# Depthwise convolution accumulated in PSUM, attention keys in tiles of 128 with the peak carried in a rotated channel, and two-bank routing, in a four-layer hybrid kernel

## The chip, the cores and the metric

The kernel runs on one core of one Trainium2 chip. The metric is the device time of one execution in microseconds (us), median of several runs. Tokens and images are all on this core; nothing is shared with another.

## The reference, cut to what matters

The input is x, 8 images of 56 x 56 tokens with 128 channels, float32. Four layers follow one another.

```
# layer 0: deformable convolution block
xp   = x @ w_in + b_in                                  # projected image
h    = gelu(batchnorm(depthwise_conv3x3(x) + dw_b))     # features
off, mask = h @ w_off + b_off, softmax9(h @ w_msk + b_msk)
y    = sum over 9 points of mask * bilinear(xp, off), per group of 32 channels
x    = x + gamma1 * layer_norm(y @ w_out + b_out)
x    = x + gamma2 * layer_norm(gelu(x @ w_fc1) @ w_fc2)
# layer 1: group norm, 3x3 convolution, product with W, added to x
# layer 2: tokens t; a linear attention term; then 64 experts, each of
#          which pools the 8 tokens that gate highest and adds to them
# layer 3:
u = layer_norm(t)
t = t + softmax(u @ u.T) @ u                            # 3136 x 3136 per image
u = layer_norm(t)
t = t + sum over the best 2 of 8 experts of p_e * (u @ W_e + b_e)
```

The softmax of layer 3 needs a number subtracted from each query's row. Both kernels take the query's own squared length, which is the score of the query against itself ("the peak").

## The kernel before, in words

**Tiles and images.** Layer 0 runs over 196 tiles of 128 tokens. The layers after it ("rest" in the code) need a whole image (3136 tokens), cut into 28 rows of 112 tokens (`TT` = 112, `IT` = 28), four of which make a chunk (`CH` = 4, `CT` = 448 tokens, `CHUNKS` = 7).

**Five interleaved threads per engine.** Every engine has one program, woven from generators: `feeds` (image n's depthwise convolution and projection into `patch_table`), `fronts` (offsets, gather indices and corner weights of a tile), `backs` (the rest of layer 0 for a tile whose patches have been gathered), `rest` (layers 1 to 3 of an image up to attention) and `routes` (the top-2 experts of layer 3, one chunk behind attention). Each `yield` gives a due time in planned units; `weave` writes the steps of one engine in order of due time. The times are a plan for the order alone: an engine works strictly in that order and waits on semaphores. The plan has 45.3 units per gather tile (`PERIOD`). An image has 24.5 tiles, 1110 units.

**The gathers.** POOL issues, per tile, 36 indirect DMAs (L552) of 128 rows into `got`, which has two buffers: the gathers of tile t + 2 wait for `sampled` of tile t, which DVE raises after L1233 (product with the corner weights, which lie in PSUM) and L1235 (sum over points and corners).

**Feeds.** Per image, DVE runs nine taps over the whole image, 3136 elements in each of 128 partitions: L1147 writes `wide` and eight times L1145 reads the shifted image from `rows`, multiplies by the tap and adds `wide`. ACT then makes the features in one instruction (L917). The plan gives a tap 11 units (3.4 in image 0). ACT and PE meanwhile make 28 tiles of the patch table per image, through banks 0 to 3.

**Scatter stage of rest.** Per chunk: PE spreads the experts' results to tokens, DVE adds them (L1274) and takes statistics, ACT makes the reciprocal root (L966, L968), DVE writes the normed rows to `val` (L1268, 112 tokens by 28 rows by 129 columns, the last one all ones). PE turns them (L562), ACT squares them (L1066, into `ksb`) and casts them to float16 (`uhi`, L1067), DVE writes the remainder to `ulo` (L1382), PE sums the squares with a column of ones (L839), and ACT copies the result to row 0 of `peak`, bfloat16 (L1070).

**Attention of rest.** For each of 7 query chunks, 28 key tiles of 112 are steps. `score(n, g)` makes three float16 matmuls of 448 columns (hi x hi, hi x lo, lo x hi, L691) and a fourth, bfloat16, that subtracts `peak` (L693), into one of three banks, `bank[g % 3]`. ACT takes the exponential into `E` (L1077, four slots). `mix(n, g)` makes four float32 products of 129 columns with `val[:, t]` (L702), accumulated in banks 3 and 4 over the 28 steps. PE's order is `mix(g)`, `score(g + 3)`. At the end of a chunk ACT copies the sums to `mixed` (L1085). The plan gives a chunk 66 units.

**Routing.** A chunk's route starts when its `mixed` is there and takes 62 units in the plan. PE makes eight expert products of 512 columns (L886), all into bank 5; DVE adds each with four instructions (L1446). The product i + 1 waits for `expert_read` of i.

## Time and profile before

| what | us |
|---|---|
| median of 3 runs | 10382.57 (10376.82 to 10396.78) |
| the profiled execution's own time | 10379.42 |
| its span | 10377.6 |
| PE, DVE, ACT, POOL busy | 6483.5 (62%), 6150.8 (59%), 2658.6 (26%), 6840.6 (66%) |
| mean granted clock of TensorE | 0.768 of full |

A busy time is that of one engine over the whole span. As stages differ in what limits them, the shares in it say little by themselves; the chain of waits and the views of single stretches say more. POOL is idle from 9600 us on, in the last image's layers 1 to 3.

### The profile page before, as it was taken

What the parts mean: (1) busy time and instruction counts of PE and PEld (TensorE: products, weight loads), DVE (VectorE), ACT (ScalarE), POOL (GpSimd) and SP (SyncE); (2) the same over time, 40 slices, a digit from 0 to 9 for tenths busy, and PEclk for the clock granted to TensorE, in tenths of its full rate; (3) what the DMA queues carried; (4) which work ended last, traced back from release to release, by engine and by line L of the source; (5) the groups of instructions that cost most, each with busy time, mean ns of one, the idle gap of its engine ahead of it and who ended that gap; (6) DMA issues with size and microseconds to landing.
All of it is one profiled execution on the core that took longest, in us unless ns stands there. A gap on an engine that the chain in (4) does not pass through costs nothing.

```text
span 10377.6 us, 109901 instructions
## 1 busy us (share of the span) xinstructions
PE 6483.5 (62%) x37220; PEld 4661.8 (45%) x37220; DVE 6150.8 (59%) x14211; ACT 2658.6 (26%) x6227; POOL 6840.6 (66%) x7064
## 2 busy tenths in 40 slices
PE   4444344785558745675567744686558745686688
PEld 3333222563346523564336622564336623464366
DVE  5555556656755666566655666666665566556323
ACT  3232211322222212222222212232223212222122
POOL 5777777766777577766777677766777677765000
PEclk6656566896779866797778967797769967797889
DMA  4333325212342125212242124211252124311300
GB/s 140 107 120 113 106 71 179 58 52 66 102 135 57 48 71 173 64 52 67 75 161 57 50 69 158 78 53 51 77 174 58 48 70 138 98 55 46 107 32 5
DMA packets 551227, 893.16 MB, mean 86 GB/s; under 512 B 147056, under 2 KB 275312, under 8 KB 548604
## 3 DMA queue, kind: packets, MB, share of 16 engines
q0 software_dynamic: 225792, 462.87, 15.9%
q1 hardware_dynamic: 324872, 423.25, 12.1%
q8 instruction: 296, 4.85, 0.2%
q14 instruction: 267, 2.19, 0.1%
HBM read 788.29 MB, written 97.26 MB: 85 GB/s over the span
## 4 chain that ended last, share of the span: by engine, by line
POOL 43%; PE 20%; DVE 18%; issue 15%; ACT 3%; DMA 1%; SPq 0%; DVEq 0%; POOLq 0%; ACTq 0%
POOL got L552 43%; PE bank L702 6%; DVE samp L1235 6%; DVE got L1233 4%; PE bank L691 4%; PE bank L886 3%; DVE xt L1446 2%; PE bank L632 2%; PE bank L693 1%; PE bank L562 1%; PE back_bank L616 1%; DMA ring<-in_e_w 0%; DVE st L1258 0%; ACT wide L1077 0%; ACT hT L957 0%
## 5 line engine op out<-in xcount | busy, mean ns | idle before, releaser
L552 POOL DMA_INDIRECT got<-patch_table,idx x7056 | 6835.4, 969 | 2734.9 <-issue 2131.1
L702 PE MATMUL bank<-rows,wide 112*112 112x129 f32 x12544 | 1750.5, 285 | 202.4 <-ACT wide L1077 200.2
L702 PEld LDWEIGHTS bank<-rows,wide 112*112 112x112 f32 x12544 | 1636.5, 185 | 518.0 <-ACT wide L1077 287.4
L1235 DVE TENSOR_REDUCE samp<-got 128x128 f32<-128x4608 f32 x196 | 1550.4, 7910 | 6.8
L1233 DVE TENSOR_TENSOR got<-got,front_bank 128x4608 f32<-128x4608 f32 x196 | 969.7, 4947 | 709.9 <-DMA got<-patch_table,idx 708.6
L691 PE MATMUL bank<-flat 128*112 128x448 f16 x4704 | 1198.1, 364 | 11.9 <-DVE flat L1382 9.6
L1077 ACT ACTIVATE wide<-bank 112x448 f32<-112x448 f32 x1568 | 810.0, 540 | 1259.3 <-PE bank L693 1256.3
L1446 DVE SCALAR_TENSOR_TENSOR xt<-bank,share,xt 112x128 f32<-112x128 f32 x1792 | 627.6, 350 | 700.4 <-PE bank L886 652.6
L886 PE MATMUL bank<-c_r_w,u4T 128*112 128x512 f32 x896 | 578.6, 732 | 482.7 <-DVE xt L1446 321.5
L580 PE MATMUL front_bank<-c_w_om,featT 128*128 128x108 f32 x392 | 113.4, 383 | 943.4 <-issue 600.0
L691 PEld LDWEIGHTS bank<-flat 128*112 128x112 f16 x4704 | 604.9, 135 | 121.4 <-issue 29.1
L1250 DVE TENSOR_TENSOR y<-back_bank,c_b_fc 128x128 f32<-128x128 f32 x196 | 57.1, 291 | 900.8 <-PE back_bank L622 900.3
L693 PE MATMUL bank<-peak,minus 128*112 128x448 bf16 x1568 | 566.4, 361 | 0.0
L580 PEld LDWEIGHTS front_bank<-c_w_om,featT 128*128 128x128 f32 x392 | 87.8, 263 | 1030.2 <-issue 1023.8
L948 ACT COPY sampT<-back_bank 128x128 f32<-128x128 f32 x196 | 51.4, 262 | 1707.4 <-PE back_bank L605 1707.4
L886 PEld LDWEIGHTS bank<-c_r_w,u4T 128*112 128x112 f32 x896 | 155.5, 203 | 641.5 <-DVE xt L1446 457.2
L632 PE MATMUL bank<-rows,fused 128*128 128x448 f32 x1008 | 423.2, 577 | 4.9 <-DVE rows L1308 4.9
L605 PE MATMUL back_bank<-c_ident,samp 128*128 128x128 f32 x196 | 77.6, 396 | 554.0 <-DVE samp L1235 553.9
L593 PE MATMUL bank<-c_w_in,flat 128*128 128x128 f32 x1792 | 353.3, 360 | 75.8 <-ACT hb L902 60.1
L593 PEld LDWEIGHTS bank<-c_w_in,flat 128*128 128x128 f32 x1792 | 313.7, 263 | 121.7 <-ACT hb L902 72.7
L616 PE MATMUL back_bank<-x1T,c_w_fc 128*128 128x128 f32 x1568 | 301.3, 352 | 51.3 <-ACT x1T L953 51.3
L622 PE MATMUL back_bank<-c_w_fc,hT 128*128 128x128 f32 x1568 | 272.0, 328 | 86.5 <-ACT hT L957 86.3
(226 smaller groups left out, 9120.3 us busy)
## 6 DMA issues: line engine op xcount, KB each, us to landing
ring<-in_e_w SPq DMA_DIRECT2D x1024, 256.0 KB
got<-patch_table,idx POOLq DMA_INDIRECT x7056
patch_table<-ring SPq DMA_DIRECT2D x224, 256.0 KB, 2.2
rows<-in_xT SPq DMA_DIRECT2D x8, 1822.0 KB, 9.7
features<-sel SPq DMA_DIRECT2D x8, 1568.0 KB, 5.8
featT<-features SPq DMA_DIRECT2D x196, 64.0 KB
xin<-in_x SPq DMA_DIRECT2D x196, 64.0 KB
x_dram<-x SPq DMA_DIRECT2D x196, 64.0 KB
```

The source lines that it names most:

```text
L552: pool.indirect_dma_start(got[:, t % 2, k], None, table, bass.IndirectOffsetOnAxis(ap=idx[:, t % 3, k:k + 1], axis=0))\
L593: nc.tensor.matmul(out[:, k * C:(k + 1) * C], stage[:, i % 4, step:step + P], cst["w_in"][:], start=(k == 0), stop=False, skip_group_check ...
L616: mm = nc.tensor.matmul(back_bank[:, j * P:(j + 1) * P], cst["w_fc1"][:, j * P:(j + 1) * P], x1T[:], start=True, stop=True)
L632: mm = nc.tensor.matmul(bank[j % 2][:, 0:CT], fused[:, k, :], grows[:, r:r + CROWS, k % 3:k % 3 + W], start=(k == 0), stop=(k == 8))
L691: nc.tensor.matmul(bank[g % 3][0:TT, 0:CT], a[:, t * TT:(t + 1) * TT], b[:, j * CT:(j + 1) * CT], start=(a is b), stop=False)
L693: nc.tensor.matmul(bank[g % 3][0:TT, 0:CT], minus1[:], peak[:, j * CT:(j + 1) * CT], start=False, stop=True).then_inc(score_ready.sem, 1)
L702: mm = nc.tensor.matmul(bank[3 + a // 2][0:TT, (a % 2) * V1:(a % 2 + 1) * V1], E[:, g % 4, a * TT:(a + 1) * TT], val[:, t, :], start=(t == ...
L886: nc.tensor.matmul(bank[5][0:TT, 0:4 * C], u4T[:, a * TT:(a + 1) * TT], cst["r_w"][:, k * 4 * C:(k + 1) * 4 * C], start=True, stop=True)\
L1077: S.activation(E[:, g % 4], bank[g % 3][0:TT, 0:CT], ACT.Exp).then_inc(E_ready.sem, 1)
L1233: V.tensor_tensor(v, v, w, ALU.mult).then_inc(weighted, 1)
L1235: V.tensor_reduce(samp[:].rearrange("p (g c) -> p g c", g=GROUPS), got[:, s].rearrange("p (g k) (q c) -> p g c (k q)", g=GROUPS, q=4), AX. ...
L1446: ins = V.scalar_tensor_tensor(x, bank[5][0:TT, e * C:(e + 1) * C], share[:, a, 4 * k + e:4 * k + e + 1], x, ALU.mult, ALU.add)
```

## The change

1. Feeds, images 1 to 7: the depthwise convolution is made in 7 chunks of 8 image rows. The accumulator of a chunk is 448 columns of PSUM bank 4 or 5; nine taps (one `tensor_scalar`, eight `scalar_tensor_tensor`) read the image from SBUF and accumulate in the bank, then ACT copies it to `wide`. A tap has 1.6 units in the plan. Image 0 keeps the old form.
2. Attention: keys in 25 tiles of 128 (the last has 64), `KT` = 25. `val` is laid out 128 tokens by 25 tiles, so DVE writes the normed rows to `un`, and SP copies them to `val` by DMA inside SBUF, 49 pieces per image.
3. The peak: PE multiplies the turned rows by an orthogonal matrix (Hadamard over the root of 128). The rows have mean zero, so channel 0 of the result is zero. The query side `uq` then gets the peak in channel 0, the key side `uhi` gets -1 there, and the three remaining matmuls of a score subtract the peak by themselves. The fourth is gone, and `peak` and `minus1` with it.
4. Scores use two banks instead of three, and routing uses bank 5 and the freed bank 2 in turn: expert product i waits for `expert_read` of i - 2 and is made one place earlier.
5. The plan: a chunk of attention has 71 units instead of 66. In `backs`, ACT's copy of `x1T` (19.5 to 19.3), PE's first feed-forward product (20 to 19.4) and ACT's gelu (21.5 to 19.5) move, and the gelu table is loaded by an instruction of its own after the copy.

```diff
-STEPS = CHUNKS * IT
+KT = -(-HW // P)
+STEPS = CHUNKS * KT
-        self.tap = 11.0 if n else 3.4
+        self.tap = 1.6 if n else 3.4
-        self.chunk = 66.0
-        self.step = self.chunk / IT
+        self.chunk = 71.0
+        self.step = self.chunk / KT
...
-        val = rows[0:TT, 0:IT * V1].rearrange("p (a c) -> p a c", a=IT)
+        val = rows[:, 0:KT * V1].rearrange("p (a c) -> p a c", a=KT)
...
+                            u3_ready.wait(sp, n, j + 1)
+                            for a, row, tile, key, count in key_parts(j):
+                                sp.dma_start(val[key:key + count, tile, 0:C], un[row:row + count, j % 2, a, :])\
+                                    .then_inc(val_landed[j % 2].sem, 16)
...
 # PE, score and mix
-                    if g >= 3:
-                        E_ready.wait(pe, n, g - 2)
-                    for a, b in ((uhi, uhi), (uhi, ulo), (ulo, uhi)):
-                        nc.tensor.matmul(bank[g % 3][0:TT, 0:CT], a[:, t * TT:(t + 1) * TT],
-                                         b[:, j * CT:(j + 1) * CT], start=(a is b), stop=False)
-                    nc.tensor.matmul(bank[g % 3][0:TT, 0:CT], minus1[:], peak[:, j * CT:(j + 1) * CT],
-                                     start=False, stop=True).then_inc(score_ready.sem, 1)
+                    out = bank[g % 2][0:k, 0:CT]
+                    if g >= 2:
+                        E_ready.wait(pe, n, g - 1)
+                    for a, b in ((uhi, uq), (uhi, ulo), (ulo, uq)):
+                        mm = nc.tensor.matmul(out, a[:, keys], b[:, j * CT:(j + 1) * CT],
+                                              start=(b is uq and a is uhi), stop=(a is ulo))
+                    mm.then_inc(score_ready.sem, 1)
...
 # PE, scatter stage
+                            u3T_ready.wait(pe, n, j + 1)
+                            nc.tensor.matmul(bank[2 + j % 2][:, 0:CT], cst["hadamard"][:], u2T[:, j % 2],
+                                             start=True, stop=True).then_inc(u3_rotated.sem, 1)
...
 # PE, routing
-                                yield now + 29 + 3.4 * i
+                                yield now + 29 + 3.4 * max(i - 1, 0)
-                                else:
-                                    expert_read.wait(pe, n, j * 2 * CH + i)
-                                nc.tensor.matmul(bank[5][0:TT, 0:4 * C], u4T[:, a * TT:(a + 1) * TT],
+                                elif i >= 2:
+                                    expert_read.wait(pe, n, j * 2 * CH + i - 1)
+                                nc.tensor.matmul(bank[5 - 3 * (i % 2)][0:TT, 0:4 * C], u4T[:, a * TT:(a + 1) * TT],
...
 # ACT, feeds and scatter stage
+                        S.copy(wide[:, j * CT:(j + 1) * CT], bank[4 + j % 2][:, 0:CT]).then_inc(conv_copied, 1)
+                            S.copy(u2T[:, j % 2], bank[2 + j % 2][:, 0:CT]).then_inc(u3T_ready.sem, 1)
+                            S.copy(uq[:, part], bank[2 + j % 2][:, 0:CT]).then_inc(uhi_ready.sem, 1)
+                            S.activation(uhi[:, part], bank[2 + j % 2][:, 0:CT], ACT.Identity,
+                                         bias=cst["minus_first"][:, 0:1]).then_inc(uhi_ready.sem, 1)
+                            if j:
+                                set_peak(n, j - 1)
...
 # DVE, feeds, images 1 to 7
+                                acc = bank[4 + j % 2][:, 0:CT].rearrange("p (h w) -> p h w", w=W)
+                                    if k:
+                                        dve.wait_ge(conv_step, 8 * g + 8 + k)
+                                        ins = V.scalar_tensor_tensor(acc, view, tap, acc, ALU.mult, ALU.add)
+                                    else:
+                                        if g >= 2:
+                                            dve.wait_ge(conv_copied, g - 1)
+                                        ins = V.tensor_scalar(acc, view, tap, None, ALU.mult)
```

## Rows read from the trace of the kernel before

**Rows 1.** The page: the chain that ended last, by engine.
```profile
POOL 43%; PE 20%; DVE 18%; issue 15%; ACT 3%; DMA 1%; SPq 0%; DVEq 0%; POOLq 0%; ACTq 0%
```

**Rows 2.** What POOL waited for, whole run: us in total, times, longest.
```profile
POOL got L552 <- issue: 2131.1, 6991, 0.5
POOL got L552 <- DVE samp L1235: 535.6, 59, 13.4
POOL got L552 <- DMA patch_table<-ring: 66.6, 1, 66.6
```

**Rows 3.** The gathers' line: ns min/median/max, first and last start.
```profile
L552 POOL DMA_INDIRECT got<-patch_table,idx x7056: 938/944/4205, 72.3 to 9575.1; - x196
```

**Rows 4.** Gathers alone up to 1200 us: length, busy us, count, clock.
```profile
0.00:1200.00 1200.00, 890.86 (x778) 0.63 0.37 119
```

**Rows 5.** Timeline of the feeds: start, us, engine, line [idle before].
```profile
292.38 3.47 DVE L1145 SCALAR_TENSOR_TENSOR wide<-rows,c_dw_w,wide 128x3136 f32<-128x3136 f32 x1
...
293.22 3.45 POOL L552 DMA_INDIRECT got<-patch_table,idx  x1 [0.30 <-issue]
...
334.46 4.96 DVE L1233 TENSOR_TENSOR got<-got,front_bank 128x4608 f32<-128x4608 f32 x1 [14.83 <-DMA got<-patch_table,idx]
...
335.72 0.94 POOL L552 DMA_INDIRECT got<-patch_table,idx  x1 [0.30 <-issue]
```

**Rows 6.** POOL's waits in image 0's attention, 1940 to 2520 us.
```profile
POOL got L552 <- DVE samp L1235: 76.6, 8, 13.4
```

**Rows 7.** Line L1382: ns min/median/max.
```profile
L1382 DVE TENSOR_TENSOR flat<-bank,flat x56: 591/617/625, 1833.2 to 9927.4; 128x448 f16<-128x448 f32 x56
```

**Rows 8.** DVE by line, 200 to 1200 us: busy, mean ns | idle before.
```profile
L1145 DVE SCALAR_TENSOR_TENSOR wide<-rows,c_dw_w,wide 128x3136 f32<-128x3136 f32 x50 | 173.8, 3476 | 0.2
L1235 DVE TENSOR_REDUCE samp<-got 128x128 f32<-128x4608 f32 x19 | 150.4, 7917 | 0.7
L1233 DVE TENSOR_TENSOR got<-got,front_bank 128x4608 f32<-128x4608 f32 x19 | 94.1, 4955 | 264.7 <-DMA got<-patch_table,idx 264.7
...
L1147 DVE TENSOR_SCALAR wide<-rows,c_dw_w 128x3136 f32<-128x3136 f32 x6 | 11.1, 1842 | 0.0
```

**Rows 9.** Timeline of one step of attention in the tail.
```profile
9938.08 0.73 PE L691 MATMUL bank<-flat 128*112 128x448 f16 x3
...
9938.65 0.35 PE L693 MATMUL bank<-peak,minus 128*112 128x448 bf16 x1
...
9938.83 1.04 PE L702 MATMUL bank<-rows,wide 112*112 112x129 f32 x8
9939.03 0.54 ACT L1077 ACTIVATE wide<-bank 112x448 f32<-112x448 f32 x1 [1.10 <-PE bank L693]
...
9939.72 0.54 PE L691 MATMUL bank<-flat 128*112 128x448 f16 x2
```

**Rows 10.** Ends of attention chunks on ACT, loaded stage, then tail.
```profile
4397.93 0.65 ACT L1085 COPY mixed<-bank 112x258 f32<-112x258 f32 x2 [4.97 <-PE bank L702]
...
4795.72 0.65 ACT L1085 COPY mixed<-bank 112x258 f32<-112x258 f32 x2 [1.67 <-PE bank L702]
...
9979.29 0.65 ACT L1085 COPY mixed<-bank 112x258 f32<-112x258 f32 x2 [3.62 <-PE bank L702]
...
10327.21 0.65 ACT L1085 COPY mixed<-bank 112x258 f32<-112x258 f32 x2 [2.10 <-PE bank L702]
```

**Rows 11.** Timeline of the scatter stage in the tail, ACT.
```profile
9903.04 0.54 ACT L1066 ACTIVATE ksb<-bank 128x448 f32<-128x448 f32 x1 [2.25 <-PE bank L562]
...
9903.48 0.53 ACT L1067 CAST flat<-bank 128x448 f16<-128x448 f32 x1
...
9908.14 0.54 ACT L1066 ACTIVATE ksb<-bank 128x448 f32<-128x448 f32 x1 [1.84 <-PE bank L562]
```

**Rows 12.** Timeline of the last route's expert products.
```profile
10347.25 1.51 DVE L1446 SCALAR_TENSOR_TENSOR xt<-bank,share,xt 112x128 f32<-112x128 f32 x4 [2.22 <-PE bank L886]
...
10348.82 2.05 PE L886 MATMUL bank<-c_r_w,u4T 128*112 128x512 f32 x2 [1.68 <-DVE xt L1446]
```

More of the change, by code:

```diff
@@ L139, in weights, with key_rows, key_parts, key_pieces @@
         return (self.hidden if i < EXPERTS else self.outs) + self.product * (i % EXPERTS)
+def key_rows(t):
+    return min(P, HW - t * P)
+def key_parts(j):
+    parts = []
+    for a in range(CH):
+        tok, end = (j * CH + a) * TT, (j * CH + a + 1) * TT
+        while tok < end:
+            count = min(end, (tok // P + 1) * P) - tok
+            parts.append((a, tok - (j * CH + a) * TT, tok // P, tok % P, count))
+            tok += count
+    return parts
+def key_pieces(s, j):
+    return sum(len(key_parts(i)) for i in range(s, j, 2))
 def image_view(dram, n):
@@ L398, in images @@
         ones_set = sem("ones_set", 1)
+        val_landed = [sem(f"val_landed{s}", 16 * key_pieces(s, CHUNKS)) for s in range(2)]
         u3_ready = sem("u3_ready", CHUNKS)
         u3_turned = sem("u3_turned", CHUNKS)
-        uhi_ready = sem("uhi_ready", CHUNKS)
+        u3T_ready = sem("u3T_ready", CHUNKS)
+        u3_rotated = sem("u3_rotated", CHUNKS)
+        uhi_ready = sem("uhi_ready", 2 * CHUNKS)
         ulo_ready = sem("ulo_ready", CHUNKS)
@@ L523, in rest @@
                         for j in range(CHUNKS):
+                            yield at.scatter + 9 * j + 4.5
+                            u3_ready.wait(sp, n, j + 1)
+                            for a, row, tile, key, count in key_parts(j):
+                                sp.dma_start(val[key:key + count, tile, 0:C], un[row:row + count, j % 2, a, :])\
+                                    .then_inc(val_landed[j % 2].sem, 16)
+                        for j in range(CHUNKS):
                             yield at.route(j) + 62
@@ L842, in rest @@
                         ones_set.wait(pe, n, 1)
+                        for s in range(2):
+                            val_landed[s].wait(pe, n, 16 * key_pieces(s, CHUNKS))
                         ulo_ready.wait(pe, n, CHUNKS)
                         peak_ready.wait(pe, n, CHUNKS)
-                        for g in range(3):
+                        for g in range(2):
                             score(n, g)
@@ L924, in feeds @@
                         steps += [(at.fill(i + 2.3), copy_out, i) for i in range(POS_TILES)]
+                        if n:
+                            steps += [(at.begin + at.tap * (9 * j + 9.5), copy_conv, j) for j in range(CHUNKS)]
                         steps.append((at.feat, feature, 0))
@@ L972, in copy_u, with set_peak @@
                     S.copy(uT[:, j], bank[3][:, 0:CT]).then_inc(uT_ready.sem, 1)
+                def set_peak(n, j):
+                    norm_ready.wait(act, n, j + 1)
+                    ulo_ready.wait(act, n, j + 1)
+                    S.copy(uq[0:1, j * CT:(j + 1) * CT], bank[4 + j % 2][0:1, 0:CT]).then_inc(peak_ready.sem, 1)
                 def copy_key(n, j):
@@ L1132, in feeds, with taps @@
                     V.tensor_tensor(bn_bias[:], bn_bias[:], cst["bn_b"][:], ALU.add).then_inc(bn_ready, 1)
+                    def taps(k, r, rows):
+                        return (irows[:, r + k // 3:r + k // 3 + rows, k % 3:k % 3 + W], cst["dw_w"][:, k:k + 1])
                     for n in range(N):
                         at = Feed(n)
[L1135 to L1148 removed]
@@ L1547, in lay_out @@
     io["ones"] = np.ones((P, 1), f)
+    turn = np.ones((1, 1), f)
+    while turn.shape[0] < P:
+        turn = np.block([[turn, turn], [turn, -turn]])
+    io["hadamard"] = turn / np.sqrt(np.float32(P))
+    io["minus_first"] = -np.eye(P, 1, dtype=f)
     return {k: np.ascontiguousarray(v) for k, v in io.items()}
```

110 lines of the change are left out of this document (64 added, 46 removed).

## The prediction, made blind

> **What bounds the kernel now.** I read the chain of waits first, then the waits of POOL, then the gathers by stretch, then the two stages that the diff touches.
>
> The chain of waits lies on POOL for 43% of the span and on its issue gaps for much of the 15% called issue [rows 1]; the table has every engine busy for 66% or less. Such a mixture says that stages have different limits. POOL does one thing: 196 tiles of 36 indirect gathers. The gathers' busy time and their issue gaps make 6835.4 + 2131.1 = 8966.5 us, and it waited 535.6 us for DVE's reduction that frees the gather buffer, 66.6 us for the first patch table [rows 2]. The first gather is at 72.3 us, the last at 9575.1 [rows 3]; it ends at 9576.0, and 9576.0 - 72.3 - 8966.5 - 535.6 leaves 1.6 us of small waits. The other 801.6 us are the last image's remaining layers, with no gathers beside them. So the ledger is 72.3 (start) + 8966.5 + 537.2 + 801.6 = 10377.6 us; around the span lie 1.8 us more (10379.4 profiled; the median shown, 10382.6, is 3 us higher, which is noise).
>
> Two of these terms hold something that can go. First, a gather has a median of 944 ns, the longest is 4205 [rows 3]. Up to 1200 us it averages 890.86/778 = 1145 ns [rows 4]; the surplus there is 778 x 0.201 = 156 us, and over the whole run 6835.4 - 7056 x 0.944 = 174 us; the other 18 are small holds all over. The timeline shows what holds them: a gather of 3.45 us begins beside the 3.47 us depthwise tap of L1145, which reads image and accumulator from SBUF; beside L1233 (one operand in SBUF, one in PSUM) a gather takes 0.94 [rows 5]. Second, the waits for the reduction come only in the attention stage: 76.6 us in image 0's [rows 6]; 535.6/7 = 76.5, so each of the seven images that overlap with gathers has the same.
>
> **Depthwise convolution in PSUM (images 1 to 7).** Removed: 7 x (8 taps of 3.48 + 1 of 1.84 us) = 208 us of DVE. Added: 7 images x 7 chunks x 9 = 441 taps of 448 elements. No row is a tap with both accumulator sides in PSUM; the nearest, L1382 with one PSUM and one SBUF input and 448 elements, takes 617 ns [rows 7]. I take 0.64 and 0.05 for the semaphore link, 0.69: 304 us, so DVE works 96 us more. Bounds: an ideal seventh of the old tap, 0.50, and twice the nearest, 1.25. DVE has cover: between 200 and 1200 us it idled 264.7 us before 19 tiles' L1233 for gathers to land, 13.9 us per tile [rows 8]. When a tile shrinks from 1000/19 = 52.6 to 45 us, 7.6 go. A feed takes 140/45.3 = 3.09 tiles of the written order, so 63 taps are 20.4 per tile, 14.1 us, where the old ones took (173.8 + 11.1)/19 = 9.7: 4.4 more. 1.9 us are left, and the double gather buffer forgives DVE a lag of 45 - 12.9 = 32 us (L1233 and L1235 take 4.95 + 7.92 = 12.9 per tile [rows 8]). At 0.78 per tap the cover is gone; at 1.25 DVE would cost 20 tiles x 20.4 x 0.47 = 190 us. Now the gain: with at most one SBUF operand the taps are of the kind beside which gathers ran at 0.94. Of the 156 us I take off 150 (0 if the hold stays, 156 if all of it is this). ACT gets 49 copies of about 0.55 us and is busy for 26% of the span (the table); hidden. If ACT were full, they would cost 27 us.
>
> What the Trainium skill says on both halves can be left out of the sum. "SBUF — State Buffer", Who interferes with whom, says that a Vector instruction with one SBUF input at most, outside the two-port modes, does not contend with GpSimd: by that all 156 us go. "VectorE: DVE Perf Modes", The TRN2 errata, speaks against cutting: a fixed extra per instruction, and a float32 formula of (N+151)/0.96 ns, an estimate of 624 ns for 448 elements; 441 of them are 275 us of DVE against 208, some 30 us less than my 304.
>
> **Attention: 25 key tiles, no peak matmul.** In the tail, where nothing disturbs it, a step is three score matmuls 0.57, peak 0.18, mix 0.89: 1.64 us from 9938.08 to 9939.72 [rows 9]. The mix's time goes by its 129 columns, so 128 keys cost what 112 do (if time went by rows, 1.02). New step 1.46. Per chunk: 28 x 1.64 = 45.9 becomes 25 x 1.46 = 36.5, 9.4 less. The tail's six chunk intervals take (10327.2 - 9979.3)/6 = 58.0 us [rows 10], so 12.1 are routing on PE and new is 48.6.
>
> With two score banks instead of three, score g+2 waits for the exponential of g, as mix g already does. PE never ran past a missing exponential before either, so the ring's third bank mattered little; an exponential lasts 0.54 and starts 0.2 after its score [rows 9], and it has 1.46 us. I allow 3 us in the tail for chunk ends, where ACT copies `mixed` first. Queued behind a late exponential on PE are the mix, the next score, and the transposes of the gather tiles.
>
> Loaded stage: five chunks took 4795.7 - 4397.9 = 397.8 us [rows 10], 79.6 each. By the written order a chunk is 66/45.3 = 1.457 tiles, so a tile took 54.6: 58.0/1.457 = 39.8 of the chunk's own PE work and 14.8 of the rest (the tile's own matmuls, and PE's idle time, most of it behind DVE's 12.9 us on a gather tile). New: a chunk is 71/45.3 = 1.567 tiles; 48.6/1.567 + 14.8 = 45.8 us per tile, against POOL's 36 x (8966.5 - 156)/7056 = 36 x 1.249 = 45.0. Over 497/45.3 = 11 tiles DVE falls behind 9 us, less than the 32 forgiven. Does this arithmetic give today's waits? 10.2 x 9.6 - 32 = 66 against 76.5, so it is 10 low. I leave 10 per image for it (slightly under): 60 us in all remain of 537. The written order gets 35 units longer per image and still ends 55 units (1.2 tiles) before the next load.
>
> **Turn, DMA of values, minus-one channel.** In the tail's scatter stage each chunk is one serial loop over DVE, PE and ACT, 9908.14 - 9903.04 = 5.1 us from one square to the next [rows 11]: root, norm, transposes, square, norm matmul, peak copy. The norm matmul leaves the loop and the rotation, float32 and 448 columns as well, takes its place. Added in the loop: an ACT copy (0.54), and two casts (0.44 apart [rows 11]) that now stand ahead of the next root. +1.4 us x 7 = 10, plus 1 for the last peak: +11 (between 5 and 25). For the seven other images it hides: the order gives a chunk 9 units. SP gets 49 DMAs per image (28 row tiles cut at 24 borders, three of which coincide), ahead of feature loads that have five tiles of lead, 1110 units per image in all to issue them; their landing has a chunk's time or more, and DVE's wait on it is two chunks back. Counted nothing; if each landed in 10 us it would add about 5 us to the tail.
>
> **Routing in two banks.** In the last route eight turns end the kernel, each with PE 2.05 and, while PE idles 1.68, DVE 1.51 [rows 12]: 8 x 3.73 = 29.8 us. Overlapped, they take 2.2 + 8 x 1.57 = 14.8 (DVE bound) to 8 x 2.05 + 1.6 = 18 (PE bound). -13. In the loaded stage DVE waits less, PE's distance behind DVE is 1.9 units as before; no further gain. The gelu table is loaded at the same place as now; zero, and two microseconds per tile either way if ACT's order hurts.
>
> **Sum.** Start 72.3; gathers 8966.5 - 150 = 8816.5; waits 60; tail 801.6 - 63 - 13 + 11 = 736.6; around 1.8. Total 9687 us, 6.7% less than 10379.4. Next in line is POOL's issue rate itself in all stages up to the last gather near 8950.
>
> **Rivals.**
> - *The attention stage still holds POOL.* For: ACT's table loads and ordered waits leave less room with two banks. Against: the ring argument. If the 14.8 us per tile become 19.8: 11 x 5.8 - 32 + 10 = 42 us per image, 293 instead of 60: 9920. Chance 0.17.
> - *The hold on gathers persists with PSUM operands.* 441 taps holding 0.6 us each are 265 us instead of 156: POOL +109 instead of -150, 9946. For: no row is this exact form. Against: L1233 in [rows 5]. Chance 0.06.
> - *Slower: the two-bank score ring does not overlap.* If each step had to wait out score 0.57, 0.3 of handshakes, exponential 0.54 and mix 0.89, it would last 2.3 us. A chunk is then 25 x 2.3 + 12.1 = 69.6, a tile 59.2, waits 7 x (11 x 14.2 - 22) = 939, the tail 7 x (57.5 - 45.9) = 81 longer than 736.6 + 63, 881: 72.3 + 8816.5 + 939 + 881 + 1.8 = 10711. It decides from 2.06 us per step, where the same sum meets today's time. Against: exponentials lie fully beside mixes in [rows 9]. Chance 0.03.
> - *The sum's mechanism holds:* 0.74, own range 9630 to 9790.
>
> A change under 0.2% (21 us) could not be told from none. Faster 0.96, same 0.01, slower 0.03. The range, with the first rival's lower half and the unknown costs: 9625 (no waits left) to 9870.
>
> **What would show it.** Gathers averaging 950 ns before 1200 us; POOL's waits for the reduction well under 200 us; last gather near 8950; score step 1.46 and chunk intervals near 49 in the tail; expert turns under 2.1 us at the end; scatter loop near 6.5. Wrong if taps exceed 0.8 us, or if attention tiles stay over 50 us apart.

## The result, and the profile after

The changed kernel takes 9983.17 us (median of 4 runs, 9978.17 to 9994.31) against 10379.69 (4 runs, 10371.47 to 10396.78) in the same session: a ratio of 0.9617 [0.9601, 0.9634], 397 us less. I had forecast 9687, 692 less, with a range up to 9870. The direction was right, the size was not, and the time lies outside the range.

The profiled execution has a span of 9976.4 us. The same ledger as in the prediction, term by term:

| term | before | forecast | after |
|---|---|---|---|
| start of the gathers | 72.3 | 72.3 | 71.2 |
| gathers and their issue gaps | 8966.5 | 8816.5 | 8803.7 |
| POOL waits for the reduction | 535.6 | 60 | 343.4 |
| from the last gather to the end | 801.6 | 736.6 | 756.6 |

So 283 of the 291 us that are missing are waits of POOL for DVE's reduction, 20 are in the tail, and the gathers gave 13 more than forecast.

The chain by engine, answering [rows 1]: DVE has come up from 18% to 28%. It is named because it ends the waits, not because it is full.

```profile
POOL 31%; DVE 28%; PE 22%; issue 12%; ACT 6%; DMA 1%; SPq 0%; DVEq 0%; ACTq 0%; POOLq 0%
```

What POOL waited for, answering [rows 2] (us in total, times, longest). There are 66 waits where there were 59; it is their sum that fell.

```profile
POOL got L583 <- DVE samp L1314: 343.4, 66, 13.5
```

The gathers' group over the whole run (busy us, mean ns), and the gathers alone up to 1200 us, answering [rows 4] (length, busy us, count, clock). The mean is back at the undisturbed 944 ns, and 904 gathers fit where 778 did.

```profile
L583 POOL DMA_INDIRECT got<-patch_table,idx x7056 | 6675.1, 946 | 2541.7 <-issue 2128.6 <-DVE samp L1314 343.4 <-DMA patch_table<-ring 68.2
...
0.00:1200.00 1200.00, 853.61 (x904) 0.62 0.40 130
```

The tap's group in the same kernel, 200 to 1200 us, and the timeline of taps with gathers beside them, answering [rows 8] and [rows 5]. A tap lasts 0.69 us, and no gather in this stretch exceeds 0.95.

```profile
L1222 DVE SCALAR_TENSOR_TENSOR bank<-rows,c_dw_w,bank 128x448 f32<-128x448 f32 x347 | 238.0, 686 | 9.4
...
400.81 5.04 DVE L1222 SCALAR_TENSOR_TENSOR bank<-rows,c_dw_w,bank 128x448 f32<-128x448 f32 x7
401.02 0.94 POOL L583 DMA_INDIRECT got<-patch_table,idx  x1 [0.31 <-issue]
402.27 0.95 POOL L583 DMA_INDIRECT got<-patch_table,idx  x1 [0.30 <-issue]
```

Attention in the tail, answering [rows 9, 10]. One step is 9696.26 - 9694.82 = 1.44 us, as forecast. But twice in these 4 us PE still waits for an exponential (the brackets with L1138): ACT had copied `mixed`, or made the route's root, first. The group of the `mixed` copies spans six chunks: (9940.7 - 9643.1)/6 = 49.6 us each, where 48.6 was forecast (its last start, 9941.0, is the second copy of the last pair, 0.3 after the first).

```profile
9692.70 0.65 ACT L1146 COPY mixed<-bank 112x258 f32<-112x258 f32 x2 [2.16 <-PE bank L735]
9693.85 1.13 PE L735 MATMUL bank<-rows,wide 128*112 128x129 f32 x8 [0.51 <-ACT wide L1138]
9694.82 0.35 PE L724 MATMUL bank<-uq,flat 128*128 128x448 f16 x1
9696.26 0.35 PE L724 MATMUL bank<-uq,flat 128*128 128x448 f16 x1
9696.27 0.30 ACT L1015 ACTIVATE rs<-mv,c_eps 112x4 f32<-112x4 f32 x1 [2.04 <-DVE mv L1341]
9697.28 1.13 PE L735 MATMUL bank<-rows,wide 128*112 128x129 f32 x8 [0.29 <-ACT wide L1138]
...
L1146 ACT COPY mixed<-bank x14: 374/377/379, 9643.1 to 9941.0; 112x258 f32<-112x258 f32 x14
```

The scatter loop in the tail, answering [rows 11]: 6.15 us from one square to the next here, 5.9 to 7.5 in the loops before it. The mean of the six is 6.3 (the first square is at 9563.38), where the kernel before has 4.8 (9897.55 to 9926.44): 1.45 more, with +1.4 forecast. The 5.1 of [rows 11], from which 6.5 came, is one of its longer loops. And the last route's products, answering [rows 12]: DVE's 32 additions stand back to back in 12.33 us, with 2.21 ahead of them, 14.5 in all (forecast 14.8 to 18, from 29.8).

```profile
9594.85 0.54 ACT L1124 ACTIVATE ksb<-bank 128x448 f32<-128x448 f32 x1 [1.11 <-PE bank L870]
...
9601.00 0.54 ACT L1124 ACTIVATE ksb<-bank 128x448 f32<-128x448 f32 x1 [1.34 <-PE bank L870]
...
9961.01 12.33 DVE L1528 SCALAR_TENSOR_TENSOR xt<-bank,share,xt 112x128 f32<-112x128 f32 x32 [2.21 <-PE bank L925]
```

Now the loaded stage. From the second to the seventh `mixed` of an image, the mean over seven images is 80.8 us per chunk, 79.6 before; by the formula of the prediction a tile takes 80.8/1.567 = 51.6 us where 45.8 was forecast, and the "rest" is 51.6 - 49.6/1.567 = 19.9 us and not 14.8. That is what the first rival had supposed (19.8, waits 293, 9920). Part of what fills it shows in PE's waits for exponentials in five chunks, first after (1887 to 2291 us), then before (2040 to 2438 us):

```profile
PE bank L735 <- ACT wide L1138: 49.9, 25, 7.3
```

```profile
PE bank L702 <- ACT wide L1077: 16.5, 15, 5.7
```

The timeline of a gather tile's part in it, first ACT, then PE. ACT copies `x1T`, loads the gelu table (1.28), makes four gelus (1.14), loads the old table (1.28), and only then makes the next exponential. PE has fc1 (L647) to do and then stands 3.14 us. Of the eight tiles in the five chunks five have this stall of 3.1, two a shorter one (1.4 and 2.3) and one a longer (below); together they are 25.4 of the 49.9 us.

```profile
2120.82 0.27 ACT L1001 COPY x1T<-back_bank 128x128 f32<-128x128 f32 x1 [1.90 <-PE back_bank L643]
2121.11 1.28 ACT L1002 ACT_TABLE_LOAD   x1
2122.40 1.14 ACT L1006 ACTIVATE hT<-back_bank,c_b_fc 128x128 f32<-128x128 f32 x4
2123.56 1.28 ACT L1009 ACT_TABLE_LOAD   x1
2124.85 0.54 ACT L1138 ACTIVATE wide<-bank 64x448 f32<-64x448 f32 x1
...
2121.14 1.16 PE L647 MATMUL back_bank<-x1T,c_w_fc 128*128 128x128 f32 x8 [0.35 <-ACT x1T L1001]
2125.44 2.06 PE L735 MATMUL bank<-rows,wide 64*112 64x129 f32 x8 [3.14 <-ACT wide L1138]
```

The stall costs more than its length. TensorE's granted clock in this trace has two levels, 1.00 (2.4 GHz) and 0.50 (1.2 GHz). It was 1.00 from 2120 to 2124 us, while PE made fc1 and then stood; behind the stall it is 0.50 (2126 to 2132 us), and the mix above takes 2.06 us where it takes 1.04 at full clock. The row of this stretch (length, then busy us and count of PE, PEld, DVE, ACT, POOL, then clock, DMA share, GB/s):

```profile
2126.00:2132.00 6.00, 6.00 (x27) 5.21 (x27) 3.23 (x16) 1.76 (x5) 4.68 (x5) 0.50 0.18 55
```

So the rest can be split, by PE's busy and idle time in the same five chunks of all seven images and in the tail. Before, 9.4 us of the 14.8 per tile are PE's idle time and 5.5 its busy time (clock 0.91 to 0.92 in the loaded stage, 1.00 in the tail); after, 11.9 and 8.0 of the 19.9 (clock 0.86 to 0.87). Half of the growth is idle time, and half is PE at the lower clock with the same matmuls.

Another 14.6 us of the 49.9 are two waits of 7.3 for a different reason: an instruction of the route (once the exponential of `pr`, once the root `rs`, L1015) stands in ACT's order ahead of the next exponential of the scores, and waits itself 9.94 and 9.29 us for DVE, which is in its 12.9 us on a gather tile. With the old order (e1, below) these two waits are still there (7.2 and 7.6). The first of them:

```profile
1905.90 0.23 ACT L1161 ACTIVATE pr<-rlog 112x32 f32<-112x32 f32 x1 [9.94 <-DVE rlog L1491]
```

### The profile page after: what moved, and what is told of

The parts are those of the page before. It is cut to its first block, busy times and chain, and to the rows that moved or that the text cites. A ratio compares the mean times of both kernels' runs of the same rounds, so it can differ in the third digit from the quotient of the medians.

```text
span 9976.4 us, 104005 instructions
## 1 busy us (share of the span) xinstructions
PE 6169.6 (62%) x33916; PEld 4232.7 (42%) x33916; DVE 6227.8 (62%) x14589; ACT 2688.8 (27%) x6234; POOL 6677.6 (67%) x7062
## 4 chain that ended last, share of the span: by engine, by line
POOL 31%; DVE 28%; PE 22%; issue 12%; ACT 6%; DMA 1%; SPq 0%; DVEq 0%; ACTq 0%; POOLq 0%
POOL got L583 31%; DVE samp L1314 10%; DVE got L1312 6%; PE bank L735 6%; PE bank L724 3%; PE bank L663 3%; PE bank L925 2%; DVE xt L1528 2%; PE back_bank L653 1%; DVE st L1337 1%; ACT L1009 1%; PE bank L593 1%; ACT L1002 1%; ACT hT L1006 1%; ACT wide L1138 1%
## 5 line engine op out<-in xcount | busy, mean ns | idle before, releaser
L583 POOL DMA_INDIRECT got<-patch_table,idx x7056 | 6675.1, 946 | 2541.7 <-issue 2128.6
L735 PE MATMUL bank<-rows,wide 128*112 128x129 f32 (+1 forms) x11200 | 1648.0, 294 | 489.4 <-ACT wide L1138 488.3
L735 PEld LDWEIGHTS bank<-rows,wide 128*112 128x112 f32 (+1 forms) x11200 | 1510.6, 192 | 846.2 <-ACT wide L1138 612.9
L1138 ACT ACTIVATE wide<-bank 128x448 f32<-128x448 f32 (+1 forms) x1400 | 736.4, 540 | 1320.4 <-PE bank L724 1315.2
L724 PE MATMUL bank<-uq,flat 128*128 128x448 f16 (+1 forms) x2800 | 1053.2, 377 | 16.6 <-ACT uq L1026 15.7
L925 PE MATMUL bank<-c_r_w,u4T 128*112 128x512 f32 x896 | 534.9, 696 | 346.4 <-DVE xt L1528 206.5
L724 PE MATMUL bank<-flat 128*128 128x448 f16 (+1 forms) x1400 | 527.3, 377 | 0.0
L996 ACT COPY sampT<-back_bank 128x128 f32<-128x128 f32 x196 | 51.6, 263 | 1289.8 <-PE back_bank L636 1289.8
L724 PEld LDWEIGHTS bank<-uq,flat 128*128 128x128 f16 (+1 forms) x2800 | 290.6, 104 | 185.8 <-issue 61.9
L647 PE MATMUL back_bank<-x1T,c_w_fc 128*128 128x128 f32 x1568 | 313.0, 361 | 70.2 <-ACT x1T L1001 70.2
L647 PEld LDWEIGHTS back_bank<-x1T,c_w_fc 128*128 128x128 f32 x1568 | 267.5, 258 | 128.0 <-ACT x1T L1001 126.7
```

The lines of the kernel that those rows point to most:

```text
L583: pool.indirect_dma_start(got[:, t % 2, k], None, table, bass.IndirectOffsetOnAxis(ap=idx[:, t % 3, k:k + 1], axis=0))\
L647: mm = nc.tensor.matmul(back_bank[:, j * P:(j + 1) * P], cst["w_fc1"][:, j * P:(j + 1) * P], x1T[:], start=True, stop=True)
L724: mm = nc.tensor.matmul(out, a[:, keys], b[:, j * CT:(j + 1) * CT], start=(b is uq and a is uhi), stop=(a is ulo))
L735: mm = nc.tensor.matmul(bank[3 + a // 2][0:TT, (a % 2) * V1:(a % 2 + 1) * V1], E[0:k, g % 4, a * TT:(a + 1) * TT], val[0:k, t, :], start=( ...
L925: nc.tensor.matmul(bank[5 - 3 * (i % 2)][0:TT, 0:4 * C], u4T[:, a * TT:(a + 1) * TT], cst["r_w"][:, k * 4 * C:(k + 1) * 4 * C], start=True ...
L1138: S.activation(E[0:k, g % 4], bank[g % 2][0:k, 0:CT], ACT.Exp).then_inc(E_ready.sem, 1)
```

## The experiments

Three causes are possible for the missing gain: the new order in `backs` (theory A), two score banks where there were three (B), or the plan's pace of 71 units (C; in e1's expectation C is something else, that the new order helps). Ratios are to the kernel before, run on the same chip in the same session (its medians there: 10367.8 to 10375.2). "Waits" are POOL's for the reduction, "chunk" the mean loaded chunk of all seven images, "tail" from the last gather's end.

### The order of layer 0 on ACT and PE

**e1_old_order**: x1T, fc1 and gelu back in their old places, no gelu table load of its own.

```diff
-                        yield now + 19.3          # ACT, x1T
+                        yield now + 19.5
-                        S.preload_act_table_set("gelu_and_others")
-                        yield now + 19.5          # ACT, gelu
+                        yield now + 21.5
-                        yield now + 19.4          # PE, fc1
+                        yield now + 20
```

> The changed kernel with layer 0's ACT and PE order of before: x1T copy at 19.5, fc1 at 20, gelu at 21.5, no gelu table load of its own. Theory A (the new order makes ACT go from the x1T copy through two table loads and four gelus with no exponential between, so PE stalls 3.1 us in every tile of the attention stage): the stall shrinks to about 1.5 us, 8 tiles in five chunks lose some 12 of the 50 us that PE waits there for exponentials, the loaded chunk falls from 80.8 to about 78, and POOL's 343 us of waits fall by 7 x 11 x 1.6 = 123 to about 220: 9860 us. Theory B (two score banks take away ACT's lead, the order does not matter): 9983 within 20. Theory C (the order helps, as ACT's table load now lies beside fc1): 10000 to 10060.

Measured: 9714.38 us, ratio 0.9362 [0.9346, 0.9377], 269 us less than the changed kernel; waits 78.5, chunk 74.9, tail 747.1. Theory A holds, with twice the effect that I gave it: POOL's waits fell by 265 us where I had 123. The time is 27 us from my first forecast, the waits 18. The timeline of one tile shows why: an exponential now stands between the `x1T` copy and the gelus, and PE, which has a mix, a score and a product to do in the meantime, never idles.

```profile
2153.56 0.27 ACT L1001 COPY x1T<-back_bank 128x128 f32<-128x128 f32 x1 [1.90 <-PE back_bank L643]
2153.72 0.55 ACT L1137 ACTIVATE wide<-bank 128x448 f32<-128x448 f32 x1
2154.29 1.28 ACT L1005 ACT_TABLE_LOAD   x1
2155.58 1.14 ACT L1005 ACTIVATE hT<-back_bank,c_b_fc 128x128 f32<-128x128 f32 x4
2156.74 1.28 ACT L1008 ACT_TABLE_LOAD   x1
2158.04 0.98 ACT L1137 ACTIVATE wide<-bank 128x448 f32<-128x448 f32 x2
...
2155.73 1.04 PE L735 MATMUL bank<-rows,wide 128*112 128x129 f32 x8
2158.92 1.04 PE L735 MATMUL bank<-rows,wide 128*112 128x129 f32 x8
```

The clock accounts for a good part of what I had left out. PE's waits for exponentials fall from 488.3 to 330.8 us over the run. But the five chunks of an image (mean of seven) go from 403.9 to 374.4 us, and of these 29.5 us 11.6 are PE's own busy time, 297.8 to 286.2 for the same matmuls; only the other 17.9 are idle time. The rows of the second image, first after, then e1:

```profile
3017.30:3422.00 404.70, 298.97 (x1748) 221.69 (x1746) 259.39 (x659) 118.60 (x266) 283.51 (x301) 0.87 0.20 56
```

```profile
2980.90:3353.00 372.10, 284.97 (x1749) 211.59 (x1748) 257.53 (x659) 116.22 (x265) 281.46 (x298) 0.91 0.22 60
```

**e5_order_only**: the new places stay, the gelu table's own load goes.

```diff
-                        S.preload_act_table_set("gelu_and_others")
```

> The changed kernel without the gelu table load of its own; the new places (x1T 19.3, fc1 19.4, gelu 19.5) stay, and the load comes in front of the first gelu. It splits the 269 us that e1_old_order gave. Theory A1 (the places are the cause: no exponential stands between the x1T copy and the gelus): the load no longer lies beside fc1, the stall after fc1 grows from 3.1 to about 4.1 us, and the time is 10000 to 10080. Theory A2 (the early load is the cause): it comes down to about 9714. Half and half would be 9850.

Measured: 9971.01 us, 0.9611 [0.9595, 0.9627]; waits 330.7. The places are the cause; the load of its own gains nothing. I had expected its absence to cost; the intervals of the two overlap. A reason for that lies in the changed kernel's trace: when the route's exponential of `pr` falls between the early load and the gelus, the table goes back and forth, and PE stands 5.98 us. This happens in only 7 of the 196 tiles, so it can be a part of the reason at most.

```profile
2217.80 1.28 ACT L1002 ACT_TABLE_LOAD   x1
2219.09 1.28 ACT L1161 ACT_TABLE_LOAD   x1
2220.39 0.23 ACT L1161 ACTIVATE pr<-rlog 112x32 f32<-112x32 f32 x1
2220.64 1.28 ACT L1006 ACT_TABLE_LOAD   x1
...
2224.98 1.42 PE L735 MATMUL bank<-rows,wide 128*112 128x129 f32 x5 [5.98 <-ACT wide L1138]
```

**e10_order_only_on_before**: the new places and the table load in the kernel before.

> The kernel before with the changed kernel's order of x1T, fc1 and gelu and its own gelu table load, nothing else. Theory A1 (the written order sets ACT's lead, the number of score banks does not): each tile in the attention stage stalls PE about as much longer as in the changed kernel, 10.2 instead of 11 tiles and all of it is past DVE's forgiven 32 us, so 250 to 300 more: 10620 to 10670. Theory B3 (with three banks ACT is further ahead and covers it): 10370 to 10430.

Measured: 10557.04 us, 1.0177 [1.016, 1.0194], 184 us slower; waits 712.9, tail 805.8. Three score banks don't cover it. It is less than the 250 to 300 that I expected, which had simply carried e1's figure over.

### How far ACT is written ahead of PE

**e6_exp_early** and **e18_exp_early_1_unit**: the changed kernel with its order and table load, exponentials due 2 units and 1 unit earlier.

```diff
-                            yield at.attend + at.step * g + 0.5
+                            yield at.attend + at.step * g - 1.5     # e18: - 0.5
```

> The changed kernel, new order and table load kept, with ACT's exponentials due 2 units earlier (step - 1.5 and not + 0.5), so that one more of them stands ahead of the x1T copy about seven times in ten. Theory A1 (what counts is how many exponentials ACT's written order puts ahead of the gelus, not the banks): PE's stall after fc1 falls from 3.1 to about 1.6 us, the time to 9710 to 9800. Theory B2 (with two banks the next score is not there yet, so ACT waits in front of the x1T copy and the stall only moves): 9960 to 10050.

> The changed kernel (new order, two and two banks) with the exponentials 1 unit earlier instead of 2 (step - 0.5). One unit is 0.35 of a step: if each tile wins in proportion to how often one more exponential stands ahead of the x1T copy, about half of e6's 338 us: 9790 to 9850. If the first exponential ahead does it all in any tile and ties in the order decide: near 9645 or near 9983.

Measured: e6 9645.17 us, 0.930 [0.9285, 0.9316], waits 10.6, tail 730.0; e18 9793.51 us, 0.9448 [0.9433, 0.9464], waits 156.5. One number in the order is worth 338 us, more than the old order and more than the 183 to 273 that I expected, and half of the shift gives 190 of them. Two rows of e6 over the whole run: POOL's wait is gone, and PE's wait for exponentials has fallen from 488.3 (264 times) to this.

```profile
POOL got L583 <- DVE samp L1314: 10.6, 20, 2.6
...
PE bank L735 <- ACT wide L1138: 131.0, 109, 5.9
```

The timeline of a tile in e6: the hold of ACT is the same 4.0 us, from the `x1T` copy to the first exponential. But one exponential more was made ahead (at 1994.61), so that PE has a mix for that time, and the next exponential is there when it is wanted.

```profile
1994.61 0.53 ACT L1138 ACTIVATE wide<-bank 128x448 f32<-128x448 f32 x1
1998.30 0.27 ACT L1001 COPY x1T<-back_bank 128x128 f32<-128x128 f32 x1 [3.16 <-PE back_bank L643]
...
2002.33 0.98 ACT L1138 ACTIVATE wide<-bank 128x448 f32<-128x448 f32 x2
...
1998.61 1.16 PE L647 MATMUL back_bank<-x1T,c_w_fc 128*128 128x128 f32 x8 [0.36 <-ACT x1T L1001]
1999.61 1.04 PE L735 MATMUL bank<-rows,wide 128*112 128x129 f32 x8
2002.92 1.13 PE L735 MATMUL bank<-rows,wide 128*112 128x129 f32 x8
```

**e7_old_order_exp_early**: both mended.

> e1_old_order with the exponentials 2 units earlier as well. Theory A1: PE's 331 us of waits for exponentials fall further, POOL's 78 us of waits go to under 30, the time is 9650 to 9690. Theory B2: ACT waits in front of other work that tiles need, the time is 9714 or up to 9800.

Measured: 9639.94 us, 0.9291 [0.9276, 0.9307], 10 us below the forecast; waits 19.1, tail 724.7. It can't be told from e6 (the intervals overlap); both beat the changed kernel by some 340 us.

**e16_before_exp_early**: the same in the kernel before, 1.6 units earlier.

> The kernel before with its exponentials 1.6 units earlier (step - 1.1 and not + 0.5, as far as the chunk's end lets them go), nothing else. If ACT's written lead was short there too: PE's 200 us of waits for exponentials fall by some 80, POOL's 536 of waits by 50 to 100, 10270 to 10320. If three banks and longer steps covered it: 10374 within 20.

Measured: 10259.20 us, 0.9889 [0.9872, 0.9905], 116 us faster, 11 beyond what I expected; waits 414.0. So the kernel before lacked the lead too, with three banks. PE's waits for exponentials over the whole run are 90.6 us (82 times), where it has 200.2 (162 times) without the shift.

### The banks

**e3_one_bank_route**: all expert products in bank 5. **e2_three_banks**: as e3, and scores in banks 0 to 2; PE then writes score g + 3 behind mix g, as in the kernel before.

```diff
-                                yield now + 29 + 3.4 * max(i - 1, 0)
+                                yield now + 29 + 3.4 * i
-                                nc.tensor.matmul(bank[5 - 3 * (i % 2)]...   # waits for i - 2
+                                nc.tensor.matmul(bank[5]...                 # waits for i - 1
-                    out = bank[g % 2][0:k, 0:CT]                            # e2 alone
+                    out = bank[g % 3][0:k, 0:CT]
```

> The changed kernel with all eight expert products in bank 5 again (two score banks stay, bank 2 idle in attention). All theories: the tail's last route is 13 us longer and nothing else, 9983 + 13 = 9996, the wait of POOL stays at 343. If the alternating banks matter in the loaded stage (DVE waits 0.5 to 1.5 us less for each of 8 products in 49 chunks), POOL's waits rise by 50 to 150 and the time is 10050 to 10150. If they hurt there (PE makes a product ahead of a step of attention), it falls under 9960.

> As e3_one_bank_route, and bank 2 goes back to the ring of scores, so that ACT may be two exponentials ahead of PE's mixes and not one. Theory B (the lead is what is missing): PE's 488 us of waits for exponentials fall toward the 200 of before, POOL's waits fall from 343 to under 200, and the time is 9830 to 9870. Theory A and my prediction (PE never ran past a missing exponential, so the third bank matters little): the same as e3_one_bank_route within 20 us, some 9996.

Measured: e3 10237.04 us, 0.9869 [0.9852, 0.9885], waits 560.7, chunk 85.3, tail 789.9; e2 10252.32 us, 0.9878 [0.9861, 0.9894], waits 577.5. Alternating the bank is worth 254 us, where the prediction had 13 and e3's expectation 50 to 150 at most; the third score bank is worth nothing here. PE's wait for DVE's additions over the whole run, in e3: it was 206.5 us (74 times) in the changed kernel.

```profile
PE bank L925 <- DVE xt L1528: 386.0, 237, 11.9
```

And where it arises, in the timeline of e3's tail. Between the product at 9904.41 and the next one PE has little more than one mix; DVE's four additions last until 9906.62, and the product goes off only then. The other bank lets it go at once.

```profile
9904.41 0.59 PE L925 MATMUL bank<-c_r_w,u4T 128*112 128x512 f32 x1
9904.84 1.04 PE L735 MATMUL bank<-rows,wide 128*112 128x129 f32 x8
9905.11 1.51 DVE L1528 SCALAR_TENSOR_TENSOR xt<-bank,share,xt 112x128 f32<-112x128 f32 x4 [2.24 <-PE bank L925]
9906.68 1.11 PE L925 MATMUL bank<-c_r_w,u4T 128*112 128x512 f32 x2 [0.22 <-DVE xt L1528]
```

**e8_old_order_one_bank**, **e13_old_order_three_banks**: the same pair in the old order. **e14_one_bank_exp_early**, **e17_three_banks_exp_early**: the pair once more, exponentials 2 units early too.

> e1_old_order with all expert products in bank 5. In the changed kernel one bank cost 254 us. If PE's wait for DVE at each product simply adds to the attention stage (52.0 and not 49.7 us per tail chunk, and more in the loaded one), and no slack is left under it, it costs the same here: 9940 to 9980. If e1's 78 us of waits mean that the stage now has room in DVE's forgiven 32 us, it costs the tail's 33 us and 50 to 100 of waits: 9800 to 9850. By my prediction only the last route pays: 9727.

> e8_old_order_one_bank with three score banks. If the third bank gave ACT a lead that only the old order lets it use: PE's 324 us of waits for exponentials fall to about 200, POOL's waits from 268 to 100 or less, 9750 to 9800. If the number of banks never mattered (my ring argument): 9946 within 15.

> e8_old_order_one_bank with the exponentials due 2 units earlier. If the 210 us of waits that my sum missed are ACT's missing lead: POOL's waits fall from 268 to under 80, the tail's chunk by 1.8 us to 50.3, the time is 9730 to 9770. If they are PE's waits for DVE's reads of the one bank: no more than 75 us fall (as from e1_old_order to e7_old_order_exp_early), 9870 to 9930.

> e14_one_bank_exp_early with three score banks. If a third bank counts only when ACT's order lets it run ahead: POOL's waits fall from what e14 has to under 60, 9700 to 9750. If two banks hold all the lead that an order 2 units (0.7 steps) earlier asks for: 9796 within 15.

| | two score banks | three |
|---|---|---|
| new order (e3, e2) | 10237.04, waits 560.7 | 10252.32, waits 577.5 |
| old order (e8, e13) | 9946.17, waits 268.1 | 9952.52, waits 273.7 |
| old order, early (e14, e17) | 9796.49, waits 127.0 | 9769.91, waits 98.7 |

Ratios: e8 0.9592 [0.9576, 0.9608], e13 0.9594 [0.9578, 0.961], e14 0.9442 [0.9426, 0.9457], e17 0.9421 [0.9406, 0.9437]. My expectation that the old order would let the third bank count (in e13) failed; with early exponentials the medians differ by 27 us, but the ratios' intervals overlap, so a small gain is likely and not shown. e14 lies between its two answers (9730 to 9770, and 9870 to 9930), so both causes named there have a part; e17 lies between its own as well (9700 to 9750, and 9796 within 15) and settles nothing. One expert bank costs 232 us in the old order (e8 against e1) and 157 with early exponentials (e14 against e7).

**e11_two_and_two_on_before**: two score banks and alternating expert banks in the kernel before.

> The kernel before with two score banks and the expert products in banks 5 and 2 in turn, 28 key tiles and four matmuls per score as before. By e8_old_order_one_bank, alternating banks are worth 232 us in the new kernel, where I had 13. If that holds as well with the old steps: 10374 - 230 to - 300, some 10080 to 10140. If it is worth that much only with 25 steps: 10360. If two score banks cost lead, which e2_three_banks did not show: above 10374.

Measured: 10217.85 us, 0.985 [0.9834, 0.9867], 155 faster; waits 404.7, chunk 77.9, tail 770.3. Less than in the new kernel and than the 230 to 300 that I expected, but twelve times what I gave it.

### The other parts alone, and the pace

**e9_conv_only**: the convolution in PSUM in the kernel before. **e15_all_but_attention**: e9 and e11 together.

> The kernel before with the convolution in PSUM for images 1 to 7 and nothing else of the change. The gathers lose the surplus as in the changed kernel (6835.4 to about 6675 us, 160 off); the attention stage is not touched, so POOL's 535.6 us of waits and the tail of 801.6 stay: 10374 - 160 = 10214. If DVE's 96 us more come back as waits of POOL at the feeds: up to 10310. If part of the changed kernel's lost gain sat here, POOL's waits would rise over 600.

> The kernel before with the convolution in PSUM, two score banks and alternating expert banks, in the old order: e1_old_order without the 128-key tiles, the turned rows and the 71 units. If the parts add up: 10374 - 153 - 155 = 10066, and the attention part is worth 10066 - 9714 = 352 us, where I had 477 (POOL's waits, at one bank) and 52 (tail). If they interfere, so that each uses DVE's same slack: over 10090.

Measured: e9 10219.74 us, 0.9846 [0.9829, 0.9862], 153 less, waits 527.5, tail 804.8; e15 10075.14 us, 0.9711 [0.9695, 0.9727], 300 less, waits 410.2. The parts add up to within 10 us. So the convolution is worth 153, the banks 155, the attention part 10075 - 9714 = 361 (with its 71 units), and the order takes 269 away.

**e4_chunk_66**: the changed kernel at 66 units. **e12_best_chunk_68**: e7 at 68.

```diff
-        self.chunk = 71.0
+        self.chunk = 66.0     # e12: 68.0
```

> The changed kernel with 66 planned units per chunk of attention instead of 71, as before. If a tile's time is the chunk's own PE time over the tiles in a chunk plus a rest of 19.9 us: 49.7/1.457 + 19.9 = 54.0 us against 51.6, waits 7 x (10.2 x 9.0 - 22) = 488 against 343, time 10128; the tail does not move. If the rest is stalls that belong to a chunk and not to a tile, so that a tile of fewer steps would be as long: the chunk 51.6 x 1.457 = 75 us, waits 7 x (10.2 x 6.6 - 22) = 317, time 9957. If the 20 us that the tail is late come from the long attention stage of the image before the last, its 25 units less (about 25 us) bring them back in either case: 10108 or 9937.

> e7_old_order_exp_early with 68 planned units per chunk. POOL's waits there are 19 us, so the stage has room; image 6's attention ends 21 units earlier, which takes up to 20 us off the time between the last gather and the last image's layers (756.5 us of tail against 730.1 with 66 units in e4_chunk_66). If that holds and the waits stay under 30: 9620 to 9630. If a tile's time rises past POOL's pace (47.9/1.50 + rest of about 16 = 48 us against 46 now): waits 40 to 100, 9650 to 9700.

Measured: e4 10112.69 us, 0.975 [0.9734, 0.9766], waits 490.4, tail 730.1; e12 9652.34 us, 0.9308 [0.9293, 0.9324], waits 34.4, tail 717.0. So the wider pace is not what costs time (theory C): going back loses 130 us. In e4 the formula with a rest of 19.9 per tile gives the waits (488), and 10108 with the earlier tail, 5 us off; its tail begins earlier as supposed: the last `mixed` of the image before the last lies 63.3 us ahead of the last gather's end instead of 15.6, and the last image's `ob` (the experts' result, L1445) comes 311.8 us behind that end instead of 333.4. In e12 `ob` did not come earlier (310.2 us behind, 309.3 in e7); the tail is 7.7 less, 6.2 of it shorter chunks, and the waits are 15 more: no gain. e7 already had what e4 won there.

## Why the prediction was wrong, step by step

**The step that failed.** "The gelu table is loaded at the same place as now; zero, and two microseconds per tile either way if ACT's order hurts." The table does load at the same place in the sequence of ACT's own work, but I did not write out what stands on either side. With the `x1T` copy at 19.3 and the gelus at 19.5 hardly an exponential can stand between them (0.2 units of a step of 2.84); at 19.5 and 21.5, 0.7 of one does. That costs 269 us in the changed kernel (e1) and 184 in the one before (e10); e5 puts it on the places, not on the load. The two microseconds per tile that I had named as the other possibility would have made 154 over the 77 tiles in attention stages (7 x 11, as in the sum); POOL's waits moved by 343.4 - 78.5 = 265, 3.4 per tile. The stall alone, 157 us less of PE's waits over 77 tiles, is 2.0 of it; the rest is mostly that PE's matmuls took longer at the lower granted clock (11.6 us per 7.8 tiles, 1.5 each), and no term of the sum had a change of the clock. The first rival had named this place and nearly this size (chance 0.17); that two banks were the reason is not borne out (e2, e10).

**The rest of 14.8 us per tile.** I held it constant. Most of it is PE's idle time (9.4 of the 14.8), part of that for ACT's order; the other 5.5 are the tile's own work and PE's lower clock beside it. With the order of before, one expert bank and the new steps (e8) it is 78.9/1.567 - 52.0/1.567 = 17.2, and the chunk's own part is 52.0 and not 48.6: 2.4 and 2.2 us more per tile. The waits are 268 and not 60: here alone 208 us were missing. 141 of those go with earlier exponentials (e14), shown; the last 127 - 60 = 67 are in PE's 389 us behind the one bank, shown only in so far as e7, with two banks, has 19.

**Routing: "no further gain" in the loaded stage.** Wrong by some 200 us in the good direction. e8 against e1: the tail is 41 us longer with one bank (52.0 against 49.6 per chunk makes 17, the last route 15; I had only that, 13), the waits 190. "PE's distance behind DVE is 1.9 units as before" overlooked that PE's next product comes after one or two steps, which had become shorter, while DVE's four additions had not, and that DVE's long instructions on a gather tile can stand ahead of them (the first is in e3's rows above; how the 190 divide between the two was not tried).

These two errors cancel. That e1 comes within 27 us of 9687 proves my sum right in its total only: it was 208 us too hopeful on the attention stage with one expert bank and 190 too cautious on what the second one gives. That they nearly meet is luck.

**The ring argument** ("PE never ran past a missing exponential before either, so the ring's third bank mattered little") was right, in two pairs of runs; in the third pair (early) the bank may be worth a little. What it left out is that PE's lead over a missing exponential is made by ACT's written order: an exponential due 0.5 units before its mix, while its scores were there two steps earlier, meets every other thing that ACT does first.

**The attention step** was right (1.44 for 1.46); the chunk in the tail missed by a microsecond (49.6 for 48.6), and with early exponentials it is 47.8. PE's waits for exponentials, of which the tail's rows above show two, are 9.2 us in the last five chunks and 2.6 in e6, 1.3 per chunk. **The convolution** was right: 0.69 us per tap; the gathers' surplus of 150 went (160.3 busy and 2.5 of gaps); DVE's 96 us more stayed covered (e9: waits 527.5). **The last route** (14.5) and **the scatter loop** (1.45 more for 1.4) were right. **The tail** came out 20 us long, and not in its own work: `ob` comes 333.4 us behind the last gather instead of 313.9, since the image before it ends later against the gathers; e4 shows it, and e7 fits (309.3, with the last `mixed` of that image 42.0 us ahead).

On table loads the Trainium skill, "ScalarE: Activation LUTs", What ACT_TABLE_LOAD costs, gives about 1.28 us for the load and about as much again for a drain. The load agrees; the drain isn't seen here: in the rows above the gelu begins 0.01 us after its table. With it, an estimate from that page, ACT's hold would be some 6.8 us and not 4.0.

## What to carry to other kernels

Where engines run in a written order, the step that moves is not priced by its duration but by what can no longer stand between its neighbours: write out the producer's instructions around it and count how much work the consumer has in hand when the block starts. A ring of buffers gives a lead only if the producer's order uses it; look at how early each product is due, before adding banks (here one constant was worth 338 us, a third bank at most 27). And a residual per tile that was found by subtraction ("the rest") was here two thirds waiting, and did not stay when the work beside it shrank: split it into idle and busy time, and look at the granted clock of that stretch, before it is carried over.

## What the runs showed of the hardware

TensorE's granted clock fell from 1.00 to 0.50 behind the 3.14 us in which it stood (rows above), and the mix behind it took 2.06 us for 1.04; of the 29.5 us that the old order gave back in five chunks, 11.6 were PE's busy time. A table load of its own ahead of its use was undone by an exponential in between, at 1.28 us for each of two more loads; I had not expected the planned order to let one in. And the last key tile, with half the rows, saves nothing: in the changed kernel's tail a mix over 64 keys takes as long as one over 128.

```profile
9689.90 1.13 PE L735 MATMUL bank<-rows,wide 128*112 128x129 f32 x8
...
9691.53 1.13 PE L735 MATMUL bank<-rows,wide 64*112 64x129 f32 x8
```
